# Self attention: causal mask by GpSimd selects on the exponentials, value matmuls one head later

### What is the reference?

```python
x = layer_norm(hidden_states, ln1_w, ln1_b)
q = (x @ q_w + q_b) / math.sqrt(HEAD)
k = x @ k_w + k_b
v = x @ v_w + v_b
split = lambda t: t.reshape(b, s, H, HEAD).transpose(0, 2, 1, 3)
q, k, v = (split(q), split(k), split(v))
scores = jnp.einsum('bhqd,bhkd->bhqk', q, k)
causal = jnp.tril(jnp.ones((s, s), bool))
scores = jnp.where(causal, scores, neg)
attn = jax.nn.softmax(scores, axis=-1)
ctx = jnp.einsum('bhqk,bhkd->bhqd', attn, v)
ctx = ctx.transpose(0, 2, 1, 3).reshape(b, s, D)
hidden = resid + (ctx @ o_w + o_b)
resid = hidden
xt = layer_norm(hidden, ln2_w, ln2_b).reshape(T, D)
# then layer norm, a router, two of 16 experts for each token, and the sum with hidden
```

### What was edited?

The mask matmuls (and their triangular matrix) are gone. Instead GpSimd sets, after each exponential, the part of the diagonal blocks of `E` above the diagonal to zero: three affine selects for each head, two of 128x128 and one of two blocks at once, each waiting for the exponential that wrote its block and counting the semaphore `causal`. The value matmuls wait for `causal` instead of `t_free`, and each is issued one head later: key tile h - 1 in step (g, h), the last tile in the first step of the next group. The copy of `psO` by ScalarE moves from head 3 to head 0 of the next step. GpSimd's roots and copies for the routing, before in one piece behind the value copies of the last groups, are spread between the selects of the last two groups.

```diff
--- before.py
+++ after.py
@@ -2818,7 +2818,7 @@
         self.ones_at = H * (DH + 1)
         self.QS, self.KS = sb("QS", [TR + 3, 4, HG, S], BF), sb("KS", [TR + 3, 4, HG, S], BF)
         self.mv, self.std, self.r = sb("mv", [P, NT, 2]), sb("std", [P, 2, NT]), sb("r", [P, 2, NT])
-        self.identb, self.triub = sb("identb", [P, P], BF), sb("triub", [P, P], BF)
+        self.identb = sb("identb", [P, P], BF)
         self.trilw, self.onesb = sb("trilw", [P, S]), sb("onesb", [3, HG, S], BF)
         self.q_parts = nc.dram_tensor("q_parts", (3, P, NT * P), BF).ap()
         self.k_parts = nc.dram_tensor("k_parts", (3, P, NT * P), BF).ap()
@@ -3068,7 +3068,6 @@
                 nc.vector.memset(sa.Vh[:, :, :, sa.DH:sa.DH + 1], 1.0)
                 nc.vector.memset(sa.V[:, :, sa.ones_at:], 0.0)
                 nc.vector.tensor_copy(sa.identb[:], m.ident)
-                nc.vector.tensor_copy(sa.triub[:], m.const["triu"])
                 nc.vector.memset(sa.trilw[:, 0:S - P], 0.0)
                 nc.vector.tensor_copy(sa.trilw[:, S - P:S], m.const["tril"])
                 nc.vector.memset(sa.onesb[:], 1.0).then_inc(const_ready, 1)
@@ -3177,7 +3176,7 @@
     BF = mybir.dt.bfloat16
     DH, TR, V = sa.DH, sa.TR, sa.V
     QS, KS, max_parts, stack_in = sa.QS, sa.KS, sa.max_parts, sa.stack_in
-    trilw, identb, triub = sa.trilw, sa.identb, sa.triub
+    trilw, identb = sa.trilw, sa.identb
     with ExitStack() as ctx:
         sb = lambda s, shape, dt=F32: ctx.enter_context(nc.sbuf_tensor(f"{nm}_{s}", shape, dt))
         ps = lambda s, shape: ctx.enter_context(nc.psum_tensor(f"{nm}_{s}", shape, F32))
@@ -3203,7 +3202,7 @@
         mp_ready, tm_full, tm_done = sem("mp_ready"), sem("tm_full"), sem("tm_done")
         vg_ready, av_full, og_done, to_full = sem("vg_ready"), sem("av_full"), sem("og_done"), sem("to_full")
         rin_done, divided = sem("rin_done"), sem("divided")
-        newton_step, biased = sem("newton_step"), sem("biased")
+        newton_step, biased, causal = sem("newton_step"), sem("biased"), sem("causal")
         ot_full, ot_done, p_full, p_free = sem("ot_full"), sem("ot_done"), sem("p_full"), sem("p_free")
         route, OT = last.route, last.OT
         route.banks(psS[:, 1], psS[:, 0], psS[:, 2], range(last.ROUTED))
@@ -3273,17 +3272,37 @@
 
             own = Own(pool, newton_step)
 
+            def cut(g, h):
+                for k, group in enumerate(TG):
+                    pool.wait_ge(t_free, g.n(12, 3 * h + k + 4))
+                    if len(group) == 2:
+                        at = E[:, g.par, h, S:EW].rearrange("p (a x) -> p a x", a=2)[:, :, 0:P]
+                        pattern = [[0, 2], [1, P]]
+                    else:
+                        at = E[:, g.par, h, EO[group[0]]:EO[group[0]] + P]
+                        pattern = [[1, P]]
+                    nc.gpsimd.affine_select(out=at, in_=at, pattern=pattern, compare_op=ALU.is_ge, fill=0.0, base=0,
+                                            channel_multiplier=-1).then_inc(causal, 1)
+
+            def route_batches(r, h):
+                if (r, h) == (14, 1):
+                    route.root(pool, own, 0)
+                if (r, h) == (14, 2):
+                    route.root(pool, own, 1)
+                if (r, h) == (15, 0):
+                    route.second_copies(pool, 0)
+                    route.root(pool, own, 2)
+                if (r, h) == (15, 2):
+                    route.second_copies(pool, 1)
+
             for r in range(NGR):
                 g = At(0, r)
                 pool.wait_ge(av_full, g.n(1, 1))
                 at = (r % 4) * HG * (DH + 1)
                 nc.gpsimd.tensor_copy(VG[:, g.par], V[:, g.b * TB:(g.b + 1) * TB, at:at + VW4]).then_inc(vg_ready, 1)
-                if r == NGR - 2:
-                    route.root(pool, own, 0)
-                    route.root(pool, own, 1)
-                    route.second_copies(pool, 0)
-            route.root(pool, own, 2)
-            route.second_copies(pool, 1)
+                for h in range(HG):
+                    cut(g, h)
+                    route_batches(r, h)
             pool.wait_ge(m.wiped, 64)
             pool.wait_ge(route.slots_ready, 1)
             pool.wait_ge(route.pay_done, 1)
@@ -3318,16 +3337,14 @@
                     pe.wait_ge(t_free, g.n(12, 3 * h + k + 1))
                     tiles = place(group, lambda t: (TB - t) * P)
                     for n, (t, at, wd) in enumerate(tiles):
-                        pe.matmul(psT[:, k, at:at + wd], KS[0:TR + 3, g.slot, h, t * P:(t + 1) * P], QS[0:TR + 3, g.slot, h, t * P:S],
-                                  start=(n == 0), stop=False, skip_group_check=True)
-                        last = pe.matmul(psT[:, k, at:at + P], identb[:], triub[:], start=False,
-                                         stop=(n == len(tiles) - 1), skip_group_check=True)
+                        last = pe.matmul(psT[:, k, at:at + wd], KS[0:TR + 3, g.slot, h, t * P:(t + 1) * P], QS[0:TR + 3, g.slot, h, t * P:S],
+                                         start=(n == 0), stop=(n == len(tiles) - 1), skip_group_check=True)
                     last.then_inc(t_full, 1)
 
             def values(g, j):
 
                 if j == 0:
-                    pe.wait_ge(t_free, g.n(12, 15))
+                    pe.wait_ge(causal, g.n(12, 12))
                     pe.wait_ge(vg_ready, g.n(1, 1))
                     pe.wait_ge(og_done, g.n(1, 1))
                 for h in range(HG):
@@ -3417,8 +3434,9 @@
                         turn_maxima(g + 1)
                     if h == 2 and (g + -2).exists():
                         turn_outputs(g + -2)
-                    if (g + -1).exists():
-                        values(g + -1, h)
+                    x, j = (g + -1, h - 1) if h >= 1 else (g + -2, TB - 1)
+                    if x.exists():
+                        values(x, j)
                     if g.exists():
                         if isinstance(g.i, int) and g.r == 0 and h == 0:
                             pe.wait_ge(sa.ones_in, 64)
@@ -3452,8 +3470,8 @@
                         if not isinstance(x.i, int) or x.r >= 2:
                             act.wait_ge(max_in[x.par], x.i * 32 + 16 * (x.r // 2))
                         nc.scalar.copy(MT[:, x.par], psM[0:3 * HG].bitcast(BF)[:, 0:S]).then_inc(tm_done, 1)
-                    if h == 3 and (g + -1).exists():
-                        x = g + -1
+                    if h == 0 and (g + -2).exists():
+                        x = g + -2
                         act.wait_ge(av_full, x.n(1, 3))
                         act.wait_ge(to_full, x.n(1, 1))
                         nc.scalar.copy(OG, psO[:]).then_inc(og_done, 1)
```

### What does the profiler show before the change?

One profiled execution on the slowest core, in us unless ns is written; L12 is line 12 of the kernel. 1 busy time (PEld: TensorE's weight loads), 2 busy tenths in 40 slices (PEclk: granted clock), 3 DMA queues, 4 the chain that ended last, 5 costly groups with the idle time before them and its releaser, 6 DMA issues. The chain is left out here.

```text
span 1298.2 us, 26530 instructions
## 1 busy us (share of the span) xinstructions
PE 1084.1 (84%) x8602; PEld 751.5 (58%) x8602; DVE 697.9 (54%) x3341; ACT 605.0 (47%) x1521; POOL 481.3 (37%) x728
## 2 busy tenths in 40 slices
PE   6999788899939999989996868995679999962883
PEld 4778565687715666664444656884553544541773
DVE  7667375233368776645464651113748888755012
ACT  3554466324358766534222422332653666631553
POOL 4767427133307455522005454442020000067343
PEclk9999799899969999999996965997875999975887
DMA  8789611231079940010830033663050222005533
GB/s 231 236 231 181 170 40 50 65 106 54 25 124 135 178 87 1 2 56 17 171 76 1 3 103 99 174 172 113 5 168 21 59 65 70 22 19 167 144 96 102
DMA packets 141862, 124.60 MB, mean 96 GB/s; under 512 B 14014, under 2 KB 116832, under 8 KB 141736
## 3 DMA queue, kind: packets, MB, share of 16 engines
q1 hardware_dynamic: 130584, 106.77, 34.9%
q0 software_dynamic: 7168, 12.83, 3.1%
q10 hardware_dynamic: 3984, 3.42, 0.8%
HBM read 88.12 MB, written 37.70 MB: 97 GB/s over the span
## 5 line engine op out<-in xcount | busy, mean ns | idle before, releaser
L955 ACT ACTIVATE L_Z<-L_Z,L_nmx 128x154 f32<-128x154 f32 x256 | 105.1, 412 | 43.2 <-DVE L_nmx L1002 43.1
L3483 DVE CUSTOM_DVE_ANT_0 L3s_masked<-L3s_psS,L3s_trilw 128x512 f32<-128x512 f32 (+3 forms) x256 | 109.8, 487 | 24.1 <-PE L3s_psS L3310 23.6
L325 POOL TENSOR_TENSOR L_Z<-L_Z,L_mx 128x512 f32<-128x512 f32 x84 | 87.6, 1043 | 66.3 <-DVE L_mx L700 66.2
L3438 ACT ACTIVATE L3s_E<-L3s_psT 128x512 f32<-128x512 f32 (+1 forms) x192 | 87.6, 529 | 49.2 <-PE L3s_psT L3323 49.0
L846 POOL TENSOR_TENSOR L_Z<-L_Z,L_rin 128x488 f32<-128x488 f32 x64 | 64.1, 1001 | 102.4 <-DVE L_rin L1010 102.4
L871 PE MATMUL L_psS<-L1k_G,L_xnT 128*128 128x462 f32 x192 | 83.5, 533 | 2.7 <-DVE L_nmx L1002 1.4
L700 DVE CUSTOM_DVE_ANT_0 L_Z<-L_psS,L_Z 128x154 f32<-128x154 f32 x256 | 63.4, 313 | 32.5 <-PE L_psS L381 31.6
L1002 DVE CUSTOM_DVE_ANT_0 L_Z<-L_psS,L_mask 128x154 f32<-128x154 f32 x256 | 67.8, 313 | 11.7 <-PE L_psS L871 11.0
L556 ACT ACTIVATE L_E<-L_psT 128x512 f32<-128x512 f32 x84 | 46.5, 596 | 55.7 <-PE L_psT L394 55.6
L1020 DVE COPY L_PT<-L_psT 122x512 f32<-122x512 f32 x64 | 43.7, 682 | 40.2 <-PE L_psT L881 39.4
L3310 PE MATMUL L3s_psS<-L3s_KS,L3s_QS 72*128 72x512 bf16 (+3 forms) x256 | 55.4, 333 | 7.8 <-issue 4.8
(11 more groups left out here) (626 smaller groups left out, 2808.7 us busy)
## 6 DMA issues: line engine op xcount, KB each, us to landing
L_Z<-in_fside_Bx16xSxS SPq DMA_DIRECT2D x16, 1232.0 KB, 7.3
L2f_w<-in_L_ffn_W SPq DMA_DIRECT2D x39, 256.0 KB, 2.7
slotsL<-empty SPq DMA_DIRECT2D x1, 8320.5 KB, 67.7
L3f_w<-in_L_ffn_fc_w SPq DMA_DIRECT2D x32, 256.0 KB, 4.2
L0f_w<-in_L_ffn_W SPq DMA_DIRECT2D x24, 256.0 KB, 4.1
L1m_cb<-comb_rows SPq DMA_DIRECT2D x6, 1024.0 KB, 10.1
L3s_QS<-q_parts SPq DMA_DIRECT2D x144, 32.0 KB
L3s_KS<-k_parts SPq DMA_DIRECT2D x48, 96.0 KB
```

The source lines that it names most:

```text
L325: nc.gpsimd.tensor_tensor(Z[:, t % NZ, h, 0:KM_], Z[:, t % NZ, h, 0:KM_], top.broadcast_to([P, HG, KM_]), ALU.subtract).then_inc(z_ready, 1)
L955: last = nc.scalar.activation(Z[:, t % 2, h], Z[:, t % 2, h], ACT.Exp, scale=-1.0, bias=nmx[:, t % 2, h:h + 1], accum_out=sums[:, t % 2, h ...
L3438: nc.scalar.activation(E[:, g.par, h, EO[group[0]]:EO[group[0]] + wd], psT[:, k, 0:wd], ACT.Exp).then_inc(t_free, 1)
L3483: last = nc.vector.tensor_tensor_reduce(masked[:, k, at:at + wd], psS[:, k, at:at + wd], trilw[:, S - wd:S], 1.0, LOW, ALU.add, ALU.max, m ...
```

### How fast was the old version?

| what | value |
|---|---|
| time, median of 3 runs | 1297.13 us (1295.1 to 1302.7) |
| the profiled execution | 1300.27 us, span 1298.2 us |
| TensorE matmuls (PE) busy | 1084.1 us, 84% |
| VectorE (DVE) busy | 697.9 us, 54% |
| ScalarE (ACT) busy | 605.0 us, 47% |
| GpSimd (POOL) busy | 481.3 us, 37% |
| last self attention: first to last exponential starts at | 990.8 us, 1147.9 us |

### What was predicted before the run?

TensorE was taken to bound the self attention stage, with VectorE close behind. Saving 0.85 us in each of about 14 groups gives 12 us, less 4 us at the end: 8 us faster, 1289 us, range 1277 to 1301.

### Faster or slower?

Run time went up by 1.3%.

The changed kernel is slower: a ratio of 1.0128 to the kernel before, 95% interval 1.0085 to 1.0170, about 16.6 us of 1299.7 us. The forecast was 8 us faster.

A forecast was written before the change was run, and what follows sets the result against it.

The forecast's parts named there:

- the mask matmuls cost TensorE 0.9 us a group: Self attention, steady part: removing 16 mask matmuls, about 0.06 us each, takes 0.9 us a group off TensorE.
- values one head later remove the wait for the last exponential: Self attention, steady part: issuing value matmuls one head later removes TensorE's wait of 0.5 us a group.
- the sign: Whole kernel: the change was predicted to make it 8 us faster, with chance 0.62 of faster.
- a group would take 8.9 to 9.0 us: Self attention, steady part: predicted period of one group of four heads, 0.85 us less than the 9.8 us before.
- TensorE then needs 8.4 us and VectorE 8.4 us: Self attention, each group: TensorE's work falls to about 8.4 us, no more than VectorE's unchanged 8.4 us.
- two engines which wait for each other would lose only half a microsecond to each other: Self attention: VectorE's reductions and TensorE's scores, 8.4 us each, still wait for each other, giving 8.9 to 9.0 us.
- a select costs 0.25 to 0.45 us: GpSimd, each group: twelve selects estimated from a 0.39 us copy, 4 to 5 us, fitting beside the group's time.
- The strongest way to a slower end: GpSimd: selects cost about 0.9 us, over 11 us a group, setting the period; about 1315 us; chance of slower 0.16.
- 4 us are given back at the end: End of the stage: value matmuls of groups 14 and 15 wait for selects behind GpSimd's 4.3 us roots; 4 us charged.

### Why was the prediction wrong?

The measured outcome is 1.3% slower, about 16.6 us. The main cause is the later order of the value matmuls: with the mask matmuls out it cost 12 us, more than the 8 us that taking the masks out had gained. The rest is GpSimd's selects. It can be put in steps, each timed against the kernel before: taking the masks out alone 0.9938; with the values one head later as well 1.0028; with selects in all but the last two groups, which keep their masks, 1.0081; with selects in the last two groups too, which is the change, 1.0128. Of about 1300 us these steps are -8, +12, +7 and +6 us. The intervals of the first two ratios lie apart; those of the last three overlap, and the last step rests on the trace as well, in which the end of the stage grew by 7.3 us. In the largest step, the later order, TensorE gets a new wait of 1.1 us in each group, and together with the missing masks it loses its full clock in part of the groups.

- That the mask matmuls cost TensorE 0.9 us a group, which would be saved: half right. With the masks taken out, nothing in their place and the exponentials scaled, a group fell from 9.81 to 9.33 us, 0.48 us, not 0.9, and the kernel took 0.9938 of the time. The masks had indeed taken 0.94 us a group from start to start, but 0.47 us of it came back in the first set of scores (2.66 us a group before, 3.13 us then), whose weight loads waited three times as long for VectorE to free a buffer (7.4 us in six groups, 2.4 before). The wait for the last exponential stayed at 0.5 us.
- That values one head later remove the wait for the last exponential, 0.5 us a group: this step failed, and with it the sign. The wait went, but with the masks in place the later order alone made a group 10.45 instead of 9.81 us, and with the masks out 9.95 instead of 9.33. Before, the longest value matmuls (1.07 us) began while VectorE divided the outputs and cut the maxima and freed no buffer of scores; one head later the shortest (0.43 us) run then, and TensorE sits idle for 1.1 us ahead of the next scores (0.6 us where the masks are kept). VectorE's stretch grew as well, from 1.53 to 1.78 us, while GpSimd's copy of the values and its selects now run beside it. TensorE's waits were summed as if each could be struck out by itself, while a move only changes which of them is met.
- That a group would take 8.9 to 9.0 us: it took 10.0 us at full clock. That TensorE then needs 8.4 us and VectorE 8.4 us was about right (8.6 and 8.8 us busy in 10.0). That two engines which wait for each other would lose only half a microsecond to each other was not worked out from the order of steps: TensorE's waits for VectorE alone came to 1.4 us a group.
- The clock was left out of the forecast. In the kernel before TensorE ran at 1.00 through the steady part. In the changed kernel the granted clock fell to 0.50 in several groups, and such a group took up to 15.7 or 16.0 us. The same was seen with the selects taken out (groups of 11.1 to 13.5 us), so that they are not needed for it. Over the executions that the ratios rest on the mean clock was 0.892 and 0.893 before, on two chips, 0.890 with the masks alone taken out, 0.891 with the values alone one head later, 0.881 with both and 0.876 with the whole change. So neither the lesser work nor the later order brings it by itself; the two together do. The waits of TensorE are the place where it falls. Between 1005 and 1145 us the traces of the six kernels with later values or selects show 18 falls from full clock, and each comes during its group's wait of 0.6 to 1.8 us for VectorE (with the values in their old steps: for the last select) or at most 1.6 us behind its end; the kernel before and the one with the masks alone taken out show none there. With the values in their old steps and selects, where TensorE waited 1.0 us for the last select, the mean clock was 0.877. That a wait of 1.1 us is enough in some groups and not in others stays without a reason. In three groups at full clock TensorE was busy 25.8 of 30.0 us in the changed kernel; before it was 55.6 of 58.9 us in six. The Trainium skill, in TensorE: Matmul & The Clock Gate, Part 1, says that the throttled state is the default and that activity releases it, with the two levels 1.2 and 2.4 GHz. The traces agree: 0.50 and 1.00 are the levels seen, and with the mask matmuls put back beside the selects the groups of 15.7 us were gone and the mean clock was 0.886.
- That a select costs 0.25 to 0.45 us, 4 to 5 us a group: right, 0.292 and 0.408 us, 4.0 us a group (twelve times the two bounds would have been 3.0 to 5.4 us). The strongest way to a slower end, a dear select with about 1315 us, came near the measured time by luck: no instruction is seen to wait for a select in the steady part, and GpSimd was not the limit there.
- That 4 us are given back at the end: the mechanism was right, the size too small. TensorE waited 5.8 us for selects of group 14 that stood behind two roots, and the end of the stage grew from 36.2 to 42.5 us; with masks instead of selects in the last two groups it was 35.2 us, and the ratio 1.0081 instead of 1.0128.

What stays open: why the selects of the first fourteen groups cost 0.5%, about 7 us (1.0081 against 1.0028, with intervals that overlap), when a group at full clock is only 0.05 us longer with them. About 0.8 us of the 7 lie at the end, where the last two groups have their masks back (35.2 against 34.4 us). The mean clock was 0.878 (0.865 to 0.887) with these selects and 0.881 (0.878 to 0.889) without; whether they cost clock or this is chance was not settled.

Putting the values back in their old steps with the selects in did not help (1.0129): a group took 9.57 us at full clock, but TensorE then waited 1.0 us in each for the last select, the clock fell in five groups, and the end took 49.3 us.

### What carries over to other kernels?

When a long piece of work is moved within a fixed order of steps, look at what the other engines do at its old and its new place: here it had covered VectorE's longest stretch without a free buffer, and the 0.5 us wait that it escaped was replaced by one of 1.1 us. Work taken off a nearly full TensorE can be worth less than its own duration, here 0.48 of 0.94 us a group, and together with new idle time it can cost the clock, which made groups of 10.0 us last up to 16.0 us here. Work given to an idle engine that runs in order stands behind all that the engine does at the end of a stage, so the last groups are to be costed by themselves.

### What did the runs show of the hardware that was not expected?

TensorE's granted clock fell to half in a stage in which, at full clock, it was busy 25.8 of 30.0 us and waited at most 1.1 us at a time: groups of 10.0 us became groups of 15.7 us. In all six traces with later values or selects each of the 18 falls between 1005 and 1145 us came during such a wait (0.6 to 1.8 us, the shortest where the masks were kept) or at most 1.6 us behind it, while waits of the same length in other groups left it at full clock.

Sixteen superfluous mask matmuls in each group, 0.53 us of time at full clock, did not show in the total (1.0127, interval 1.0061 to 1.0192, against 1.0128): in the trace with them the groups of 15.7 us were gone, two of 12.1 us were left, and the mean clock was 0.886 instead of 0.876.

Some of VectorE's small operations between SBUF buffers were longer when GpSimd worked beside them. With the values later and no selects, the one that began while GpSimd copied the values (0.39 us) took 0.38 us instead of 0.17. VectorE's reductions of the scores from PSUM were not longer beside the same copy in the kernel before (0.55 us for 128x384) or beside selects. That GpSimd's work is the reason is read from the times alone.
